# Statistics of two group norms moved from VectorE and ScalarE to GpSimd in a fused pair of depthwise convolutions

## The diff under test

GpSimd now computes the mean squares ahead of `sums1` and, for both norms, everything from the sums to scale and shift; it raises to the power of -0.5 in place of ScalarE's square root and VectorE's reciprocal with its correction step. VectorE keeps the aggregation (now ahead of the conv-1 additions in its slot) and one read of PSUM per norm; the read for the first norm now stands ahead of the copies of the gathered rows. On GpSimd the chain of the second norm and that of the first come after the gather issues and before the low parts of conv 1; the mean squares come after these.

```diff
@@ VectorE
             def take_sums(layer, u):
-                f, tmp = fin[layer], TMP[:, layer]
-                mean, msq = ST[:, layer, :, 0], ST[:, layer, :, 1]
                 dve.wait_ge(summed[layer], u + 1)
+                if u > 0:
+                    dve.wait_ge(fin[layer], u * FIN)
                 if layer == 0:
-                    v.tensor_copy(ST[:, 0, :, :], PST[:, 0:2 * NI].rearrange("p (i s) -> p i s", s=2)).then_inc(f, 1)
+                    v.tensor_copy(ST[:, 0, :, :], PST[:, 0:2 * NI].rearrange("p (i s) -> p i s", s=2)
+                                  ).then_inc(taken[0], 1)
                 else:
                     v.tensor_reduce(ST[:, 1, :, :], PST.rearrange("p (c i s) -> p i s c", c=CPU_, s=2), AXX,
-                                    ALU.add).then_inc(f, 1)
-                dve.wait_ge(f, u * FIN + 1)
-                v.tensor_tensor(tmp[:, 0], mean, mean, ALU.mult).then_inc(f, 1)
-                dve.wait_ge(f, u * FIN + 2)
-                v.tensor_tensor(tmp[:, 1], msq, tmp[:, 0], ALU.subtract).then_inc(f, 1)
-                dve.wait_ge(f, u * FIN + 3)
-                v.tensor_scalar(tmp[:, 2], tmp[:, 1], 0.0, EPS, ALU.max, ALU.add).then_inc(f, 1)
-
-            def scale_and_shift(layer, u):
-
-                f, tmp, rb = fin[layer], TMP[:, layer], RB[:, layer, u % 2]
-                mean = ST[:, layer, :, 0]
-                dve.wait_ge(root[layer], u + 1)
-                v.reciprocal(tmp[:, 4], tmp[:, 3]).then_inc(f, 1)
-                dve.wait_ge(f, u * FIN + 5)
-                v.tensor_tensor(tmp[:, 0], tmp[:, 2], tmp[:, 4], ALU.mult).then_inc(f, 1)
-                dve.wait_ge(f, u * FIN + 6)
-                v.tensor_tensor(tmp[:, 1], tmp[:, 0], tmp[:, 4], ALU.mult).then_inc(f, 1)
-                dve.wait_ge(f, u * FIN + 7)
-                v.tensor_scalar(tmp[:, 5], tmp[:, 1], -0.5, 1.5, ALU.mult, ALU.add).then_inc(f, 1)
-                dve.wait_ge(f, u * FIN + 8)
-                v.scalar_tensor_tensor(rb[:, 0], tmp[:, 4], ZS, tmp[:, 5], ALU.mult, ALU.mult).then_inc(f, 1)
-                dve.wait_ge(f, u * FIN + 9)
-                v.scalar_tensor_tensor(rb[:, 1], mean, -1.0, rb[:, 0], ALU.mult, ALU.mult).then_inc(f, 1)
+                                    ALU.add).then_inc(taken[1], 1)
@@ VectorE, slot: after the statistics of chunk t + 4, ahead of the additions of conv 1 of chunk t
+                n = t + 4
+                if real(n) and n % CPU_ == CPU_ - 1:
+                    dve.wait_ge(bn_done, NI * n + NI)
+                    for img in range(NI):
+                        v.bn_aggr(MQ1[:, img, :], BN[:, :, img, :]).then_inc(aggregated, 1)
@@ VectorE, slot: after these additions
-                n = t + 4
-                if real(n) and n % CPU_ == CPU_ - 1:
-                    dve.wait_ge(bn_done, NI * n + NI)
-                    u = n // CPU_
-                    for img in range(NI):
-                        v.bn_aggr(MQ1[:, img, :], BN[:, :, img, :]).then_inc(mq_ready, 1)
-                    dve.wait_ge(mq_ready, u * (NI + 2) + NI)
-                    v.tensor_tensor(MSQ[:], MQ1[:, :, 0], MQ1[:, :, 0], ALU.mult).then_inc(mq_ready, 1)
-                    dve.wait_ge(mq_ready, u * (NI + 2) + NI + 1)
-                    v.tensor_tensor(MQ1[:, :, 1], MQ1[:, :, 1], MSQ[:], ALU.add).then_inc(mq_ready, 1)
-
-                n = t - 3
+                n = t + 2
                 if real(n) and n % CPU_ == 0:
-                    scale_and_shift(1, n // CPU_)
+                    take_sums(0, n // CPU_)
                 n = t - 4
...
-                n = t + 2
-                if real(n) and n % CPU_ == 0:
-                    take_sums(0, n // CPU_)
-                    scale_and_shift(0, n // CPU_)
@@ ScalarE
-            def take_root(layer, u):
-                act.wait_ge(fin[layer], u * FIN + 4)
-                nc.scalar.activation(TMP[:, layer, 3], TMP[:, layer, 2], ACT.Sqrt).then_inc(root[layer], 1)
@@ ScalarE, slot: after normalise2
-                n = t - 3
-                if real(n) and n % CPU_ == 0:
-                    take_root(1, at(n) // CPU_)
@@ ScalarE, slot: at its end
-                n = t + 2
-                if real(n) and n % CPU_ == 0:
-                    take_root(0, at(n) // CPU_)
@@ GpSimd
+            def mean_squares(u):
+
+                pool.wait_ge(aggregated, NI * (u + 1))
+                g.tensor_tensor(MSQ[:], MQ1[:, :, 0], MQ1[:, :, 0], ALU.mult).then_inc(mq_ready, 1)
+                pool.wait_ge(mq_ready, 2 * u + 1)
+                g.tensor_tensor(MQ1[:, :, 1], MQ1[:, :, 1], MSQ[:], ALU.add).then_inc(mq_ready, 1)
+
+            def scale_and_shift(layer, u):
+
+                f, tmp, rb = fin[layer], TMP[:, layer], RB[:, layer, u % 2]
+                mean, msq = ST[:, layer, :, 0], ST[:, layer, :, 1]
+                pool.wait_ge(taken[layer], u + 1)
+                g.tensor_tensor(tmp[:, 0], mean, mean, ALU.mult).then_inc(f, 1)
+                pool.wait_ge(f, u * FIN + 1)
+                g.tensor_tensor(tmp[:, 1], msq, tmp[:, 0], ALU.subtract).then_inc(f, 1)
+                pool.wait_ge(f, u * FIN + 2)
+                g.tensor_scalar(tmp[:, 2], tmp[:, 1], 0.0, EPS, ALU.max, ALU.add).then_inc(f, 1)
+                pool.wait_ge(f, u * FIN + 3)
+                g.tensor_tensor(tmp[:, 3], tmp[:, 2], MHALF[:], ALU.pow).then_inc(f, 1)
+                pool.wait_ge(f, u * FIN + 4)
+                g.tensor_scalar(rb[:, 0], tmp[:, 3], ZS, None, ALU.mult).then_inc(f, 1)
+                g.tensor_scalar(tmp[:, 4], tmp[:, 3], -ZS, None, ALU.mult).then_inc(f, 1)
+                pool.wait_ge(f, u * FIN + 6)
+                g.tensor_tensor(rb[:, 1], mean, tmp[:, 4], ALU.mult).then_inc(f, 1)
@@ GpSimd, slot
                 if real(t - 4):
                     high_parts2(t - 4, at)
                     gather_high(t - 4)
+                if real(t - 3) and (t - 3) % CPU_ == 0:
+                    scale_and_shift(1, (t - 3) // CPU_)
+                if real(t + 1) and (t + 1) % CPU_ == 0:
+                    scale_and_shift(0, (t + 1) // CPU_)
                 if real(t + 1):
                     low_parts1(t + 1, at)
+                if real(t + 2) and (t + 2) % CPU_ == 0:
+                    mean_squares((t + 2) // CPU_)
```

More of the change, by code:

```diff
@@ L103, in conv_program @@
         ST = sb("ST", [P, 2, NI, 2], F32)
-        TMP = sb("TMP", [P, 2, 6, NI], F32)
+        TMP = sb("TMP", [P, 2, 5, NI], F32)
+        MHALF = sb("MHALF", [P, NI], F32)
         RB = sb("RB", [P, 2, 2, 2, NI], F32)
@@ L154, in conv_program @@
         bn_done = sem("bn_done")
+        aggregated = sem("aggregated")
         mq_ready = sem("mq_ready")
+        taken = [sem("taken1"), sem("taken2")]
         fin = [sem("fin1"), sem("fin2")]
         summed = [sem("summed1"), sem("summed2")]
-        root = [sem("root1"), sem("root2")]
         normed = [sem("normed1"), sem("normed2")]
@@ L168, in conv_program @@
         PREP = (3 + 3 + 2 * K1 + 1, 3 * (K2 + 1) + 3 + 3 + 2 * K2 + 1)
-        FIN = 10
+        FIN = 7
         def ring(n):
@@ L642, in _ @@
             g.memset(flat32(BAND2[:]), 0.0).then_inc(zeroed, 1)
-            pool.wait_ge(zeroed, 14)
+            g.memset(MHALF[:], -0.5).then_inc(zeroed, 1)
+            pool.wait_ge(zeroed, 15)
+            def mean_squares(u):
[19 more added lines that the diff above has]
+                g.tensor_tensor(rb[:, 1], mean, tmp[:, 4], ALU.mult).then_inc(f, 1)
             def high_parts2(n, at):
@@ L719, in sums1 @@
                 if real(u) and u % CPU_ == 0:
-                    pe.wait_ge(mq_ready, (at(u) // CPU_ + 1) * (NI + 2))
+                    pe.wait_ge(mq_ready, (at(u) // CPU_ + 1) * 2)
                     if real(t):
@@ L728, in copied @@
                 if real(t - 3) and (t - 3) % CPU_ == 0:
-                    pe.wait_ge(fin[1], (at(t - 3) // CPU_) * FIN + 1)
+                    pe.wait_ge(taken[1], at(t - 3) // CPU_ + 1)
                 if real(t + 1) and (t + 1) % CPU_ == 0:
-                    pe.wait_ge(fin[0], (at(t + 1) // CPU_) * FIN + 1)
+                    pe.wait_ge(taken[0], at(t + 1) // CPU_ + 1)
             def slot(t, at):
```

## The program it belongs to

```python
def _gn(v, G=32, eps=1e-5):
    g = v.reshape(B_, G, C_ // G, H_, W_)
    m = jnp.mean(g, axis=(2, 3, 4), keepdims=True)
    s = jnp.var(g, axis=(2, 3, 4), keepdims=True)
    return ((g - m) / jnp.sqrt(s + eps)).reshape(v.shape)
x = x + _L0_conv_ref(_gn(x), L0_conv_k)       # depthwise 3x3
x = x + _L1_conv_ref(_gn(x), L1_conv_weight)  # depthwise 7x7
```

## The kernel as it stood

| | us |
|---|---|
| time, median of 3 runs | 3100.52 (3098.58 to 3102.45) |
| time of the profiled execution | 3096.89 |
| its span, first to last instruction | 3095.1 |
| TensorE (PE) busy | 2856.5 (92%) |
| VectorE (DVE) busy | 2803.7 (91%) |
| GpSimd (POOL) busy | 2185.4 (71%) |
| ScalarE (ACT) busy | 2160.3 (70%) |
| mean granted TensorE clock | 0.975 |

### Profiler output for the unedited kernel

One profiled execution on the slowest core, in us unless ns is written; L12 is line 12 of the kernel. 1 busy time (PEld: TensorE's weight loads), 2 busy tenths in 40 slices (PEclk: granted clock), 3 DMA queues, 4 the chain that ended last, 5 costly groups with the idle time before them and its releaser, 6 DMA issues.

```text
span 3095.1 us, 76496 instructions
## 1 busy us (share of the span) xinstructions
PE 2856.5 (92%) x28676; PEld 1816.6 (59%) x28676; DVE 2803.7 (91%) x5372; ACT 2160.3 (70%) x3969; POOL 2185.4 (71%) x2322
## 2 busy tenths in 40 slices
PE   4789999999999999999999999999999999999996
PEld 2456666656656566556666666556566565566664
DVE  6769999989999999999999999999999999999985
ACT  4657767767777777677777777777767767777771
POOL 5657767767777767777777777777777776777773
PEclk9889999999999999999999999999999999999998
DMA  8998888878888888888888888888888888888866
GB/s 244 235 236 244 227 233 230 246 210 241 235 234 225 230 231 236 230 237 234 231 225 238 235 229 235 231 226 234 234 234 238 224 232 232 236 226 236 237 176 179
DMA packets 966561, 712.45 MB, mean 230 GB/s; under 512 B 102958, under 2 KB 904750, under 8 KB 966126
## 3 DMA queue, kind: packets, MB, share of 16 engines
q1 hardware_dynamic: 511534, 383.52, 45.7%
q10 hardware_dynamic: 405504, 201.38, 22.3%
q0 software_dynamic: 49152, 122.65, 16.1%
HBM read 259.73 MB, written 220.81 MB: 155 GB/s over the span
## 4 chain that ended last, share of the span: by engine, by line
DVE 30%; POOL 21%; DMA 16%; issue 13%; PE 11%; ACT 5%; ACTq 2%; SPq 1%; DVEq 0%; POOLq 0%
DMA BT<-H 16%; POOL H L654 15%; PE PS L751 6%; DVE H L478 6%; DVE X L495 6%; DVE BT L518 6%; DVE BN L487 5%; PE PS L784 4%; POOL H L676 3%; POOL BT L668 3%; ACT Z L568 3%; ACT H L565 2%; ACTq L579 2%; DVE X L459 1%; DVE TMP L428 1%
## 5 line engine op out<-in xcount | busy, mean ns | idle before, releaser
L751 PE MATMUL PS<-H,BAND 128*128 128x512 f16 x6912 | 1575.8, 387 | 19.3 <-POOL H L676 11.0
L751 PEld LDWEIGHTS PS<-H,BAND 128*128 128x128 f16 x6912 | 1019.2, 150 | 552.7 <-issue 109.5
L784 PE MATMUL PS<-BT,BAND 118*32 118x512 f16 x21504 | 1265.6, 391 | 57.2 <-issue 35.6
L676 POOL TENSOR_TENSOR H<-Z,H 128x512 f16<-128x512 f32 x768 | 841.7, 1097 | 645.6 <-ACT Z L568 644.7
L784 PEld LDWEIGHTS PS<-BT,BAND 118*32 118x32 f16 x21504 | 767.8, 132 | 506.9 <-issue 161.8
L654 POOL TENSOR_SCALAR H<-X,RB 128x512 f16<-128x512 f32 x768 | 890.5, 1171 | 79.5 <-DVE RB L449 67.5
L565 ACT ACTIVATE H<-X,RB 128x512 f16<-128x512 f32 x768 | 619.6, 807 | 464.3 <-DVE H L478 442.0
L518 DVE COPY BT<-BT 39x4256 f16<-39x4256 f16 x384 | 578.9, 1508 | 137.7 <-DMA BT<-H 127.8
L568 ACT ACTIVATE Z<-X,RB 128x512 f32<-128x512 f32 x768 | 616.0, 802 | 0.0
L548 ACT ACTIVATE Z<-X,RB 128x512 f32<-128x512 f32 x768 | 561.5, 803 | 30.6 <-issue 24.1
L495 DVE SCALAR_TENSOR_TENSOR X<-PS,SC,X 128x512 f32<-128x512 f32 x768 | 527.5, 740 | 23.8 <-PE PS L751 23.6
(11 more groups left out here) (49 smaller groups left out, 461.0 us busy)
## 6 DMA issues: line engine op xcount, KB each, us to landing
X<-in_x SPq DMA_DIRECT2D x768, 256.0 KB, 4.6
out_y<-X ACTq DMA_DIRECT2D x768, 256.0 KB, 6.2
BT<-H POOLq DMA_DIRECT2D x384, 162.1 KB, 4.8
BT<-H POOLq DMA_DIRECT2D x384, 149.6 KB, 4.9
BT<-H SPq DMA_DIRECT2D x576, 99.8 KB
BT<-H SPq DMA_DIRECT2D x384, 62.3 KB
BT<-H SPq DMA_DIRECT2D x192, 83.1 KB
rows<-v_all SPq DMA_DIRECT2D x8, 1638.0 KB, 13.2
```

The costliest lines, as they stand in the source:

```text
L676: g.tensor_tensor(part(H1, n, 1, img, O1, P1), Z[:, img, :].rearrange("p (c w) -> p c w", c=CC), part(H1, n, 0, img, O1, P1), ALU.subtract ...
L751: last = mm(PA[:, ch, :], band[:, j, ws, :], data[:, :, O1 - 1 + j:O1 - 1 + j + W], start=k == 0, stop=k == 3 * K1 - 1)
L784: last = mm(banks2(n)[b * BL:(b + 1) * BL, ch, :], band[:, j, :], rows, start=j == 0, stop=j == K2 - 1, tile_position=(0, b * BL))
```

## Timing with the edit

The edit cost 1.5% of the run time.

| | before | after |
|---|---|---|
| time, median, us | 3099.55 (3085.67 to 3102.45) | 3143.55 (3137.51 to 3153.61) |
| span of the profiled execution, us | 3095.1 | 3142.7 |
| TensorE / VectorE / ScalarE / GpSimd busy, us | 2856.5 / 2803.7 / 2160.3 / 2185.4 | 2873.8 / 2597.1 / 2135.0 / 2490.7 |
| mean granted TensorE clock | 0.975 | 0.968 |

The time before is the median with one more run than the table further up had. The kernel became slower by 1.5%: the ratio of after to before is 1.0147, 95% interval 1.012 to 1.0175. Each ratio further down is to runs of the kernel before made beside that experiment (median 3100.86 us beside the first four, 3099.55 beside the last two). One of the ten runs of the variant with the chain ahead of the gather issues was in a slower state at a lower clock (3139.06 us, 0.963), and its ratio leaves that run out.

What follows compares the result with a forecast made beforehand. The prediction took TensorE to bound the kernel (busy 2856.5 of 3095.1 us), with VectorE right behind. It estimated 75 us saved, less about 10 us for GpSimd's new waits: 3035 us, range 2975 to 3110.

Steps and rivals of the forecast that it cites:

- still ahead of 1532.62: First norm's chain on GpSimd: starting at 1528.1, it would end near 1530.7, before ScalarE's high part of conv 1.
- The length of the chain: GpSimd's chain: seven operations at VectorE's pace of 0.22 us, and 1 us more for the power.
- The forecast's way to a slower kernel: GpSimd power of 3 us or more delays ScalarE, TensorE by 1 us more per unit: 3150 us; slower, chance 0.18.
- TensorE's waits for the sums: Idle time before TensorE's two matmuls of sums, 149.5 us together, 2.3 us per unit, which the change can reach.
- The wait for the mean squares: TensorE's 97.7 us wait before the sums: shrinks by perhaps 0.5 us per unit, beside what it gains upstream.
- The wait for the squares, which was to halve: TensorE's 51.8 us wait for ScalarE's squares: about halves with 2 us less VectorE work ahead of them.
- the 320 us that were counted: VectorE's work: loses some 5 us per unit, about 320 us in all, little of it on the path.
- 75 us for the relief of VectorE: TensorE's waits before the sums: 1.2 us saved per unit, 75 us in all, before GpSimd's new waits.

Runs made afterwards that it cites:

- the first four: Kernel after with first chain ahead of gather issues (3109.1 us), VectorE's read put back (3141.68), first chain back on VectorE and ScalarE (3099.43), or power made multiplication (3117.93).
- the last two: Kernel before with the statistics left out and a fixed scale (3049.49 us), and the same with half of each output store (2922.21 us).

## Looking back

### Why the prediction was wrong

It forecast 3035 us, 65 us less than before; the kernel took 3143.55, 44 us more, outside its range, whose upper end was 3110.

**The main cause.** The change puts the first norm's chain (its sums turned into scale and shift) on GpSimd, behind four gather issues, the first of which must wait for TensorE to end a conv 2. ScalarE's first conv-1 part of a unit needs this chain and VectorE's first low part of conv 2. Read from the traces for 59 of the 64 units (the first three and the last two left out), the chain was ready before that low part in every unit before the change, by 2.9 us on average, and after it in every unit after the change, by 2.8 us on average. From there the delay runs on, through ScalarE's eight conv-1 parts and squares, TensorE's sums of the second norm, TensorE's next convolution. With the chain moved ahead of the gather issues and nothing else changed, it was again ready first, by 0.8 us on average (in 12 of the 59 units it was still second), and the kernel took 3109.1 us, the same as before within 0.4% (ratio 1.001); ScalarE's whole idle time before these parts fell from 874.8 to 819.5 us. With the chain put back on VectorE and ScalarE the kernel took 3099.43 us (ratio 1.001). Because the chain waits for TensorE and TensorE in the end for the chain, this is a loop, but not one that is tight in every unit: the first gather issue followed TensorE's conv 2 within 0.6 us in 31 of the 59 units, and in the others GpSimd came to it later by itself.

**The step that failed: "still ahead of 1532.62".** The prediction took two times of the trace before as fixed: the chain could start at 1528.1, after the gather issues, and would end near 1530.7, while ScalarE was ready only at 1532.62, so that some 2 us were to spare. Measured from TensorE's end of that conv 2, and on average over the 59 units, both sides moved. The chain's end went from 3.9 to 7.5 us, 3.6 us later where the prediction had 1.1 us. VectorE's low part, which ScalarE had been waiting for, went from 6.7 to 4.7 us, since the change relieves VectorE. So 2.9 us to spare became 2.8 us too late. The unit that was read had also been an unusual one: VectorE's copies had waited 3.03 us for gathered rows there, so that its chain ended 5.6 and its low part 8.4 us after conv 2, and not 3.9 and 6.7. From the timeline before:

```profile
1522.32 1.75 PE L784 MATMUL PS<-BT,BAND 118*32 118x512 f16 x28
...
1524.97 2.56 DVE L518 COPY BT<-BT 39x4256 f16<-39x4256 f16 x2 [3.03 <-DMA BT<-H]
...
1531.83 2.49 DVE L478 TENSOR_TENSOR H<-Z,H 128x512 f16<-128x512 f32 x4
```

A slack that is read off a trace exists only as long as what made it; here the change itself took it away.

**The length of the chain.** It was put at 2.6 us (seven operations of 0.22, and 1 us more for the power). It took 3.5 us in one unit of the trace after, from 1546.89 to 1550.42. The price of the power itself was about right: 1.10 us on average. The other six took 0.23 to 0.33 us each, on average, and the handovers between them some 0.08. These add less than 1 us; the larger part of the delay is where the chain starts. With the power replaced by a multiplication in both chains the kernel took 3117.93 us, 26 us less than with the power and still 0.7% more than before. So the power makes about half of the loss where the chain stands, and the place makes all of it avoidable. The forecast's way to a slower kernel named the right link, scale and shift that hold up ScalarE, but asked for a power of 3 us. The power took 1.1 us, and without it the kernel was still slower than before; that the 3150 us given for that case lie near the measured time is luck.

**What was right: TensorE's waits for the sums can be bought back.** The forecast wanted to regain TensorE's idle time before its two matmuls of sums. In the kernel before with the statistics simply left out, TensorE's 149.5 us before the sums fell to 32.7. The wait for the mean squares did fall in the kernel after too, from 97.7 to 48.5 us: GpSimd's mean squares were ready at 1539.84 in that same unit, before TensorE came for them at 1542.04. The change also moved VectorE's aggregation ahead of the conv-1 additions, and no run separates the two. The wait for the squares, which was to halve, grew from 51.8 to 90.1 us. And VectorE's busy time fell by 206.6 us, not by the 320 us that were counted.

**The term that was too large.** The forecast counted 75 us for the relief of VectorE. Even with the statistics left out and no work put on GpSimd, the time fell by only 50 us (3049.49, ratio 0.984): 77 of the 117 us regained before the sums came back before conv 2. The profile names nothing for most of that wait (111.5 of 133.7 us stand under "issue"). But wherever it was over 1 us, at 35 starts of a conv 2, VectorE's copy of the rows gathered by GpSimd had ended at least 2.4 us earlier. What the code still waits for there is above all the rows of the low parts, which SyncE's transfers gather; that it is these is argued from the code, not measured. That the wait hangs on DMA traffic is shown: with half of each output store left out besides, it fell from 133.7 to 45.2 us and the time to 2922.21. The page before had hinted at it in a row that wasn't used, the busy tenths of the DMA engines in 40 slices of the span:

```profile
DMA  8998888878888888888888888888888888888866
```

**What stays open.** With the chain ahead of the gather issues, the kernel is still slower than with the statistics left out, by some 50 us (ratios to before 1.001 and 0.984; 55 us between the spans of the profiled executions). TensorE's idle times before the sums (62.0 against 32.7 us) and before conv 2 (147.9 against 133.7) account for 44 of the 55. That GpSimd's parts are pushed back by the second chain is likely; no run shows it. That the rows gathered by GpSimd leave later by the length of the chain isn't what TensorE waited for: at all 35 starts of a conv 2 with more than 1 us of idle time, VectorE's copy of these rows had ended at least 2.5 us before.

### What to carry to other kernels

Before moving a short chain to an engine that is only 71% busy, ask not whether it has room but what it is waiting for just ahead of the place where the chain goes: if that wait is for the engine the chain finally feeds, a loop closes and the chain's length can count (here the power was shortened by 0.80 us and half of that came back per unit). Don't compare the chain's new end with the time its consumer started in the old trace, when that consumer was itself held up by what is being removed, and read such times in many units, not in one. And before crediting a shorter wait, look for the next one behind it: here two thirds of it reappeared at data that a busy DMA system delivers.

### What the runs showed of the hardware

**GpSimd slows down beside VectorE's fp16 copy.** In the run with the chain ahead of the gather issues, the chain meets VectorE's copies of gathered rows. From its timeline:

```profile
1521.29 2.56 DVE L493 COPY BT<-BT 39x4256 f16<-39x4256 f16 x2 [2.88 <-DMA BT<-H]
1521.31 1.34 POOL L623 TENSOR_SCALAR TMP<-TMP 128x4 f32<-128x4 f32 x1
...
1522.73 2.02 POOL L625 TENSOR_TENSOR TMP<-TMP,MHALF 128x4 f32<-128x4 f32 x1
...
1541.03 0.23 POOL L623 TENSOR_SCALAR TMP<-TMP 128x4 f32<-128x4 f32 x1
...
1541.35 1.04 POOL L625 TENSOR_TENSOR TMP<-TMP,MHALF 128x4 f32<-128x4 f32 x1
```

The same two operations took 1.34 and 2.02 us beside the copies, and 0.23 and 1.04 us twenty microseconds later, without one. It isn't a single case: in this trace the first of them (L623) took 1.24 us on average in the 13 cases in which that copy was what it mostly ran beside, against 0.24 us beside VectorE's conv-2 addition, and the power 1.90 us in 19 cases against 1.04. The Trainium skill, "GPSIMD Engine Reference", Key points, says that GpSimd shares its SBUF interfaces with VectorE and contends with some forms of VectorE instruction; this trace agrees, at 0.9 to 1 us per operation of 128x4 elements.

**A short idle time of TensorE can be paid twice.** In the kernel after, TensorE waited 2.70 us for ScalarE's squares, and the convolution behind it was slow. From its timeline and, below it, its stretches (us, then busy time of PE, PEld, DVE, ACT and POOL, the granted TensorE clock, DMA share, GB/s):

```profile
1513.12 0.40 PE L706 MATMUL PS<-SS,ONES 128*128 128x24 f32 x2 [2.70 <-ACT DUMP L558]
...
1513.37 9.70 PE L744 MATMUL PS<-H,BAND 128*128 128x512 f16 x36
...
1529.29 8.08 PE L744 MATMUL PS<-H,BAND 128*128 128x512 f16 x36
```

```profile
1505.00:1510.00 5.00, 5.00 (x96) 3.27 (x92) 4.94 (x10) 5.00 (x8) 3.22 (x3) 1.00 0.97 259
1510.00:1513.00 3.00, 0.42 (x8) 0.00 (x0) 0.93 (x1) 3.00 (x10) 3.00 (x3) 1.00 0.40 128
1513.00:1517.00 4.00, 3.88 (x11) 1.74 (x12) 3.40 (x4) 3.09 (x6) 3.44 (x5) 0.57 0.85 253
1517.00:1523.00 6.00, 6.00 (x29) 3.87 (x27) 3.91 (x7) 5.59 (x8) 5.55 (x13) 1.00 0.85 210
```

The granted clock was 1.00 before the gap and 0.57 on average from 1513 to 1517, that is mostly at the lower level of 1.2 GHz, and 1.00 again from 1517 on. The 36 matmuls took 9.70 us in place of 8.08: 1.6 us on top of the 2.7 of the gap. This doesn't happen after every gap: in the kernel before, TensorE waited 2.49 us at 1540.88, and the 36 matmuls behind it took 8.03 us. Counted over both traces, the gap before the second norm's sums was over 2 us in 20 units after and in 9 before, and the 36 matmuls behind it took over 9 us in 15 and in 4 of these. All convolutions of over 9 us together, 25 after and 17 before, took 40.6 and 25.4 us more than 8.08 us each would have: a difference of 15.2 us, beside the 17.3 us of busy time that TensorE gained. The mean clock was 0.968 after and 0.975 before, but other runs of the kernel before lay between 0.970 and 0.978, so part of this can be chance.
